# Attention and mixture of experts on eight cores: head rows moved by halves, tokens loaded later, and small work moved between engines

### What does this kernel compute?

```python
# per batch: x is 256 tokens x 128, 16 heads of 8, rotary part of 32
c_kv = x @ W_kv_down
k_rope = rotary(c_kv @ W_k_rope);  q_rope = rotary(x @ W_q_rope)
k, v, q = heads(c_kv @ W_k_up), heads(c_kv @ W_v_up), heads(x @ W_q)
scores = (q . k + q_rope . k_rope) / sqrt(8 + 32)     # the rotary term is the same for all heads
w = softmax(causal(scores))
x = layernorm(x + (w . v) @ W_o)
probs = softmax(x @ Wg);  top 2 of 8 experts, weights renormalised to a sum of 1
y = sum over experts of weight * (gelu(x @ Wu[e]) @ Wd[e])
x = layernorm(x + gelu(x @ W1) @ W2 + y)
```

### What was edited?

Head rows are moved by halves of the heads (the weights' columns are ordered for it), with the two sides of the high part in one transfer; some of these transfers are issued by ScalarE. The tokens and the rows of ones are loaded later. The rotary copies of batches 0 and 1 go to ScalarE except one half; rounding for batches 0 and 1 goes to VectorE. The maxima are transposed once and split into high and low part afterwards. Both layer norms are applied by ScalarE, from a scale and a shift that GpSimd makes. Gates are made by GpSimd. The gap of the two best logits is made once, and the logits are read from PSUM without a copy. The orders of all engines are new.

```diff
+SPREAD_DMA = []
+SPREAD_HEADS = [[(0, NH // 4)] if n in SPREAD_DMA else [(0, NH // 2), (NH // 2, NH)] for n in range(NB)]
...
 ACT_ORDER = """
-    attn_hi:0:0 copy_xT:0:0 load_wide:0:0 attn_hi:0:1 copy_ckv:0:0 copy_xT:1:0 attn_hi:0:2 copy_xT:2:0
-    copy_hi_qk:0:0 copy_ckv:1:0 round_rope:0:0 load_wide:0:1 wide_hi:0:0 copy_hi_qk:1:0 place_values:1:0
...
+    attn_hi:0:0 copy_xT:0:0 attn_hi:0:1 copy_ckv:0:0 copy_xT:1:0 copy_hi_qk:0:0 stack_heads:0:2 copy_xT:2:0
+    attn_hi:0:2 copy_ckv:1:0 load_wide:0:0 copy_xT:3:0 copy_ckv:2:0 copy_hi_qk:1:0 stack_heads:1:2 copy_ckv:3:0
+    spread_rope:0:0 place_values:0:0 copy_hi_qk:2:0 load_wide:0:1 place_values:1:0 wide_hi:0:0 spread_rope:1:0
+    copy_hi_qk:3:0 copy_max:0:0 wide_hi:0:1 load_wide:0:2 spread_rope:1:1 copy_max:0:1 exp_group:0:0
...
+    gelu:3:5 gelu:3:6 gelu:3:7 gelu:3:8 norm2:2:0 norm2:3:0 norm2:3:1
 """
 DVE_ORDER = """
...
+    attn_lo:0:0 split_x:0:0 attn_lo:0:1 split_ckv:0:0 split_x:1:0 split_qk:0:0 rotate:0:0 split_x:2:0
+    split_ckv:1:0 attn_lo:0:2 round_rope:0:0 split_rope:0:0 rotate:1:0 split_qk:1:0 split_ckv:2:0 split_ckv:3:0
+    round_rope:1:0 split_rope:1:0 spread_rope:0:1 reduce_max:0:0 split_qk:2:0 reduce_max:0:1 reduce_max:0:2
...
+    reduce_max:3:11 wide_lo:0:5 split_max:3:0 normalise:0:0 normalise:1:0 split_attnT:0:0 residual:0:0
...
 SP_ORDER = """
-    load_ones:0:0 load_tokens:0:0 stack_heads:0:0 stack_heads:0:1 stack_heads:1:0 stack_heads:1:1
-    stack_heads:2:0 stack_heads:2:1 stack_max:0:0 stack_max:0:1 stack_max:1:0 stack_heads:3:0 stack_heads:3:1
+    stack_heads:0:0 stack_heads:0:1 stack_heads:0:3 stack_heads:1:0 stack_heads:1:1 load_ones:0:0
+    stack_heads:1:3 stack_heads:2:0 stack_heads:2:2 stack_heads:2:3 stack_heads:2:1 load_tokens:0:0
+    stack_max:0:0 stack_max:0:1 stack_heads:3:1 stack_heads:3:3 stack_max:1:0 stack_heads:3:0 stack_heads:3:2
     stack_max:2:0 stack_max:3:0 store:0:0 store:1:0 store:2:0 store:3:0 store:3:1
 """
...
+        def spread_steps(engine_copy, engine, done):
+
+
+            def spread_rope(n, part):
+                stack_free(engine, n)
+                engine.wait_ge(*made["round_rope", n, 0])
+                engine.wait_ge(*made["split_rope", n, 0])
+                first, end = SPREAD_HEADS[n][part]
+                row = rope_rows[:, n % 2].rearrange("p s t -> p (s t)")
+                engine_copy(
+                    stacks[0:ROPE_ROWS, n % ST_BUFS, first:end].rearrange("p h s t -> p h (s t)"),
+                    row.unsqueeze(1).to_broadcast([ROPE_ROWS, end - first, 2 * T])).then_inc(done, 1)
...
-            def stack_heads(n, part):
+            def stack_heads(n, j):
 
                 stack_free(engine, n)
+                half, part = divmod(j, 2)
                 engine.wait_ge(*[(act_qk_hi, n + 1), (dve_qk_lo, 2 * (n + 1))][part])
                 rows = [slice(at, at + HD) for at in range(ROPE_ROWS, MAX_ROWS, HD)]
+                of = qk[half * P // 2:(half + 1) * P // 2, n % 2]
+                to = stacks[:, n % ST_BUFS, half * NH // 2:(half + 1) * NH // 2]
                 if part == HI:
-                    for side, slot in enumerate([Q_HI, K_HI]):
-                        engine.dma_start(stacks[rows[0], n % ST_BUFS, :, side, :], qk[:, n % 2, slot, :]
-                                         ).then_inc(st_heads[n][part], 16)
+                    engine.dma_start(to[rows[0]], of[:, Q_HI:K_HI + 1:K_HI - Q_HI, :]).then_inc(st_heads[n][half], 16)
                 else:
                     for group, slot in [(1, Q_HI), (2, Q_LO)]:
 
-                        engine.dma_start(stacks[rows[group], n % ST_BUFS].rearrange("p h s t -> p h (s t)"),
-                                         qk[:, n % 2, slot:slot + 2, :].rearrange("p s t -> p (s t)")
-                                         ).then_inc(st_heads[n][part], 16)
+                        engine.dma_start(to[rows[group]].rearrange("p h s t -> p h (s t)"),
+                                         of[:, slot:slot + 2, :].rearrange("p s t -> p (s t)")
+                                         ).then_inc(st_heads[n][half], 16)
...
             def max_group(n, g, bank):
 
-                if g == 0:
-
-                    for part in (HI, LO):
-                        pe.wait_ge(st_heads[n][part], HEADS_STACKED[part])
...
+                if g % HALF == 0:
+                    pe.wait_ge(st_heads[n][g // HALF], HEADS_STACKED)
+                if n == 0 and g == 0:
+                    pe.wait_ge(pool_consts, 2)
+                if len(SPREAD_HEADS[n]) == 2:
+                    if g % HALF == 0:
+                        pe.wait_ge(*made["spread_rope", n, g // HALF])
...
-            def round_max(n, j):
...
             def split_max(n, j):
...
+                at, rows = FIRST_PIECE[n] + j, NH // MAX_PIECES[n]
+                dve.wait_ge(act_max, at + 1)
+                low_part(max_rows[LO][0:rows, at, :], max_rows[HI][0:rows, at, :],
+                         bank_of["transpose_max", n, j][0:rows, 0:T], 1.0, dve_max_lo)
...
+            def norm2(n, j):
+                tiles = range(j * NT // LAST_PARTS[n], (j + 1) * NT // LAST_PARTS[n])
+                act.wait_ge(pool_shift2, n * NT + tiles.stop)
+                for t in tiles:
+                    act.activation(tokens[:, n, t, :], tokens[:, n, t, :], ACT.Identity, bias=shift[1][:, n, t:t + 1],
+                                   scale=rstd[1][:, n, t:t + 1]).then_inc(act_norm2, 1)
...
-            def norm2(n, j):
+            def deviation2(n, j):
                 tiles = slice(j * NT // LAST_PARTS[n], (j + 1) * NT // LAST_PARTS[n])
...
                 for t in range(tiles.start, tiles.stop):
-                    pool.tensor_scalar(tokens[:, n, t, :], tokens[:, n, t, :], mean_var[1][:, n, t, 0:1],
-                                       rstd[1][:, n, t:t + 1], ALU.subtract, ALU.mult).then_inc(pool_norm2, 1)
+                    pool.tensor_scalar(shift[1][:, n, t:t + 1], mean_var[1][:, n, t, 0:1], rstd[1][:, n, t:t + 1], -1.0,
+                                       ALU.mult, ALU.mult).then_inc(pool_shift2, 1)
+
+            def gate_experts(n, j):
+                pool.wait_ge(act_gap, 2 * (n + 1))
+                pool.tensor_scalar(gate[:, n, :, :], half_tanh[:, n, :, :], 1.0, 0.5 / W_SCALE, ALU.add, ALU.mult
+                                   ).then_inc(pool_gate, 1)
...
```

More of the change, by code:

```diff
@@ L124 @@
+    down:3:6@4 down:3:7@6 down:3:8@1
 """
 ACT_ORDER = """
[L126 to L130 removed]
@@ new lines @@
+    exp_group:1:2 copy_av:0:0 exp_group:1:3 load_wide:0:5 exp_group:1:4 exp_group:1:5 copy_max:2:0 exp_group:1:6
+    exp_group:1:7 exp_group:1:8 exp_group:1:9 exp_group:1:10 exp_group:1:11 wide_hi:0:4 wide_hi:0:5
+    exp_group:2:0 place_values:3:0 exp_group:2:1 exp_group:2:2 exp_group:2:3 exp_group:2:4 copy_av:1:0
+    copy_max:3:0 exp_group:2:5 exp_group:2:6 exp_group:2:7 exp_group:2:8 exp_group:2:9 exp_group:2:10
+    exp_group:2:11 copy_attnT:0:0 exp_group:3:0 exp_group:3:1 exp_group:3:2 copy_attnT:1:0 copy_av:2:0
@@ new lines @@
+    spread_rope:3:0 split_max:2:0 spread_rope:3:1 reduce_max:3:0 reduce_max:3:1 reduce_max:3:2 reduce_max:3:3
+    reduce_max:3:4 reduce_max:3:5 reduce_max:3:6 reduce_max:3:7 reduce_max:3:8 reduce_max:3:9 reduce_max:3:10
+    reduce_max:3:11 wide_lo:0:5 split_max:3:0 normalise:0:0 normalise:1:0 split_attnT:0:0 residual:0:0
+    moments1:0:0 variance1:0:0 split_attnT:1:0 normalise:2:0 split_x1:0:0 residual:1:0 moments1:1:0
+    variance1:1:0 top_values:0:0 top_experts:0:0 split_attnT:2:0 pick_experts:0:0 residual:2:0 split_hidden:0:0
@@ new lines @@
+    moments1:2:0 variance1:2:0 add_expert:0:0 split_hidden:0:2 normalise:3:0 add_expert:0:1 split_x1:1:0
+    add_expert:0:2 split_hidden:0:3 split_attnT:3:0 top_values:1:0 top_experts:1:0 pick_experts:1:0
+    add_expert:0:3 add_expert:0:4 add_expert:0:5 split_hidden:0:6 split_x1:2:0 split_hidden:0:7 split_hidden:1:0
+    add_expert:0:6 add_expert:0:7 split_hidden:1:1 add_expert:0:8 moments2:0:0 variance2:0:0 add_expert:1:0
+    add_expert:1:1 add_expert:1:2 add_expert:1:3 residual:3:0 split_hidden:1:6 moments1:3:0 add_expert:1:4
@@ L287, in build_layer @@
         rstd = [sb(f"rstd{norm}", [P, NB, NT]) for norm in range(2)]
+        shift = [sb(f"shift{norm}", [P, NB, NT]) for norm in range(2)]
         x1T = parts("x1T", [P, NB, T])
-        logits = sb("logits", [P, NB, NT, NE])
         top = sb("top", [P, NB, NT, 8])
         top_at = sb("top_at", [P, NB, NT, 8], U32)
-        gap = sb("gap", [P, NB, NT, 2])
+        gap = sb("gap", [P, NB, NT])
         half_tanh = sb("half_tanh", [P, NB, NT, 2])
@@ L309, in build_layer @@
         ld_ones = sem("ld_ones")
-        st_heads = [[sem(f"st_heads{n}_{part}") for part in (HI, LO)] for n in range(NB)]
+        st_heads = [[sem(f"st_heads{n}_{half}") for half in range(2)] for n in range(NB)]
         st_spread = [sem(f"st_spread{n}") for n in range(NB)]
@@ L392, in build_layer @@
```

(130 more changed lines are left out.)

253 lines of the change are left out of this document (113 added, 140 removed).

### Where does the old version spend its time?

How to read it: one execution, slowest core, us unless ns; L and a number is a source line. 1 busy time by engine, 2 the same in 40 slices (tenths; PEclk the granted TensorE clock), 3 DMA queues, 4 the chain that set the end, 5 groups by cost and what they waited for, 6 DMA issues and landing times.

```text
span 149.5 us, 3893 instructions; the slowest of 8 cores (145.4 to 149.5 us)
## 1 busy us (share of the span) xinstructions
PE 121.5 (81%) x1480; PEld 91.1 (61%) x1480; DVE 114.1 (76%) x294; ACT 91.9 (61%) x194; POOL 95.8 (64%) x137
## 2 busy tenths in 40 slices
PE   6855009769899899779999899797999999999920
PEld 4433006545464456346746587695999999999810
DVE  0479927599999999937957668699659898988840
ACT  3467720221668948943687789972999939857000
POOL 7224840040167892992376999691899979995944
PEclk9999755899999999969999999999999999999995
DMA  5986750065030451000000000000000010100101
GB/s 119 210 226 157 154 107 27 7 147 59 7 110 0 105 93 24 8 0 0 4 2 2 4 0 4 2 0 7 0 0 4 0 39 0 35 4 2 39 0 35
DMA packets 6590, 6.53 MB, mean 44 GB/s; under 512 B 460, under 2 KB 5676, under 8 KB 6572
## 3 DMA queue, kind: packets, MB, share of 16 engines
q1 hardware_dynamic: 5564, 3.86, 13.0%
q10 hardware_dynamic: 1008, 2.43, 6.0%
HBM read 4.12 MB, written 0.52 MB: 31 GB/s over the span
## 4 chain that ended last, share of the span: by engine, by line
PE 36%; DVE 25%; POOL 19%; issue 8%; ACT 4%; DMA 4%; SPq 1%; POOLq 1%; DVEq 0%; ACTq 0%
PE banks L562 18%; POOL probs L899 7%; DVE neg_max L983 7%; PE banks L633 6%; DVE tokens L1104 5%; PE banks L629 4%; PE avbank L676 4%; DMA xT_in<-x_turned 4%; POOL tokens L911 3%; DVE stacks L975 3%; PE banks L657 2%; ACT probs L824 2%; POOL rstd L920 2%; POOL tokens L924 2%; POOL hid_lo L432 2%
## 5 line engine op out<-in xcount | busy, mean ns | idle before, releaser
L983 DVE TENSOR_REDUCE neg_max<-banks 128x2 f32<-128x512 f32 (+1 forms) x48 | 29.9, 681 | 7.0 <-PE banks L633 7.0
L899 POOL TENSOR_SCALAR_AFFINE_SELECT probs<-probs 128x256 f32<-128x256 f32 (+1 forms) x48 | 25.5, 556 | 12.4 <-ACT probs L824 11.9
L432 POOL TENSOR_TENSOR hid_lo<-wide_in,hid_hi 128x512 f16<-128x512 f32 x23 | 27.6, 1226 | 5.6 <-ACT wide_in L856 5.6
L824 ACT ACTIVATE probs<-banks 128x512 f32<-128x512 f32 x48 | 25.6, 599 | 6.5 <-PE banks L657 6.5
L855 ACT ACTIVATE hid_hi<-banks 128x512 f16<-128x512 f32 x36 | 23.2, 644 | 5.8 <-PE banks L562 5.7
L629 PE MATMUL banks<-causal,ident_bf 128*128 128x256 bf16 (+1 forms) x48 | 16.9, 352 | 11.8 <-issue 9.1
L562 PE MATMUL banks<-wide_hi,hid_hi 128*128 128x128 f16 x144 | 25.2, 219 | 0.6 <-POOL hid_lo L432 0.5
L562 PE MATMUL banks<-wide_lo,hid_hi 128*128 128x128 f16 x144 | 25.2, 219 | 0.0
L562 PE MATMUL banks<-wide_hi,hid_lo 128*128 128x128 f16 x144 | 25.2, 219 | 0.0
L1104 DVE SCALAR_TENSOR_TENSOR tokens<-banks,gates,tokens 128x128 f32<-128x128 f32 x64 | 19.4, 344 | 5.6 <-PE banks L562 3.9
L856 ACT ACTIVATE wide_in<-banks 128x512 f32<-128x512 f32 x36 | 23.4, 651 | 0.0
(11 more groups left out here) (130 smaller groups left out, 269.7 us busy)
## 6 DMA issues: line engine op xcount, KB each, us to landing
wide_in<-w_up ACTq DMA_DIRECT2D x3, 384.0 KB, 8.0
wide_in<-w_down ACTq DMA_DIRECT2D x3, 384.0 KB, 3.5
stacks<-qk SPq DMA_DIRECT2D x8, 128.0 KB
xT_in<-x_turned SPq DMA_DIRECT2D x4, 128.0 KB, 5.5
tokens<-x SPq DMA_DIRECT2D x1, 512.0 KB, 12.9
stacks<-qk SPq DMA_DIRECT2D x8, 64.0 KB
out<-tokens SPq DMA_DIRECT2D x3, 128.0 KB, 1.9
rope<-rope_tables SPq DMA_DIRECT2D x1, 256.0 KB, 5.0
```

Of the source, the lines that this page charges most:

```text
L432: engine.tensor_tensor(hid[LO][:, e, :], hid_full[:, e, :], hid[HI][:, e, :], ALU.subtract).then_inc(semaphores["split_hidden"], 1)
L824: act.activation(probs[:, g, :], bank_of["score_group", n, g], ACT.Exp, scale=SCORE_SCALE).then_inc(act_exp, 1)
L899: pool.affine_select(out=block_of, in_=block_of, compare_op=ALU.is_ge, fill=0.0, base=0, pattern=[[0, heads], [1, P]], channel_multiplier= ...
L983: dve.tensor_reduce(maxima(n)[:, t, piece, HI, first:first + nh], bank_of["max_group", n, g].rearrange("p (h k) -> p h k", h=nh), AX_X, AL ...
```

### How long did it take before?

| | before |
|---|---|
| median of 3 runs | 151.27 us (151.12 to 151.59) |
| profiled execution | 151.3 us; span of the slowest core 149.5 us |
| busy TensorE / VectorE / ScalarE / GpSimd | 121.5 / 114.1 / 91.9 / 95.8 us |
| VectorE busy, 30 to 60 us | 29.16 of 30 us |
| TensorE busy, 10 to 20 and 20 to 30 us | 2.44 and 6.80 of 10 us, granted clock 0.83 and 0.65 |
| TensorE busy, 100 to 140 us | 39.05 of 40 us |

### What did the forecast say?

The prediction took transfer waits to bound the opening, then VectorE's queue, then TensorE. Gains of 5 (start), 1 (VectorE's stretch) and 2 us (end) made 8 us: 151.3 to 143.3 us, between 139.5 and 147.5 us.

### Faster or slower?

Change in run time: -4.7%.

The changed kernel takes 144.86 us (median of 4 runs, 143.36 to 145.89), the kernel before 151.43 us beside it. The ratio is 0.953, with a 95% interval of 0.941 to 0.964. The profiled execution is the quickest of the four: 143.4 us, with a span of 141.4 us on the slowest core, against 149.5 us before. Ratios and their intervals leave out executions in a slower state of the cores and medians do not, so a ratio can differ from the quotient of two medians.

The account below looks back on a forecast made before the run.

Parts of the forecast that it names:

- The largest term: Opening: first max group moves from 22.3 to about 17 us once head rows go ahead of the tokens; 5 us gained.
- what is left is the head rows of batch 0, which stand in SyncE's queue behind the 512 KB of tokens: Opening: the 9.13 us wait before the first max group comes from tokens that take 12.9 us to land.
- ScalarE's rotary copy ends near 17 us and becomes the new last wait: Opening: half of batch 0's rotary copies, at most 4.4 us on ScalarE from near 12.5 us, then holds the first max group.
- VectorE's stretch: About 30 to 60 us, VectorE's queue the limit: rounding of maxima leaves the path, part given back; 1 us gained.
- Norms on ScalarE: End of the kernel: short shifts and ScalarE replace GpSimd's normalisation ahead of last hidden splits and stores; about 2 us gained.
- The middle: Stretch where TensorE is the limit: gates leave VectorE there, and nothing was counted for them.
- the gates: They leave VectorE while TensorE is the limit; counted as nothing.
- The strongest way to a slower kernel: Three ScalarE rotary copies, 13 us together, ahead of first row maxima and exponentials; later norms delay gelus: 153 us; slower 0.04.

### Why was the prediction right in its time and wrong in its main reason?

The time was forecast at 143.3 us (139.5 to 147.5), 8 us less than before; it is 144.86 us, 6.6 less. The range holds it, but that the sum came out is luck. The largest term was given to the wrong part of the change, and a cost of about 4 us that the prediction did not see was made up for by gains that it had not counted.

**Main cause.** The kernel starts earlier because the head rows of batch 0 are there earlier. Moving them by halves of the heads is enough for that: put into the kernel before by itself (with the two sides of the high part in one transfer), it takes the time to 147.55 us (the kernel before took 150.65 to 153.22 us beside it, one run of 163 us aside), a ratio of 0.968 (0.960 to 0.976), the span from 149.5 to 145.6 us and the first max group from 22.28 to 17.92 us. From the issue of the last head transfer that this group needs to its start, 8.8 us pass in the kernel before and 5.6 us with halves (medians of the eight cores). The new orders help by a second way: they issue the first head transfer 1.6 us earlier. With whole rows in the changed kernel the first max group therefore still comes at 18.6 us in that median, against 21.1 before and 17.7 changed, and the kernel takes 147.04 us.

**The step that failed: "what is left is the head rows of batch 0, which stand in SyncE's queue behind the 512 KB of tokens".** The 9.13 us of idle time were rightly given to the head rows, and wrongly to what stood ahead of them. With the tokens loaded late and nothing else changed, the first max group came at 21.77 us instead of 22.28 (21.0 and 21.1 in the median of the cores), and the kernel took 154.32 us, no quicker than before. What holds the group is the transfer of the head rows itself: whole rows moved at 53 to 63 GB/s, by which the 0.393 MB of a batch take some 7 us (an estimate). The step went by exclusion and by a landing time (12.9 us) alone. The queue of the kernel before shows when the transfers were issued:

```profile
4.50 0.40 SPq L534 DMA_DIRECT2D tokens<-x  x1
10.07 1.77 SPq L484 DMA_DIRECT2D stacks<-qk  x2
11.89 1.42 SPq L489 DMA_DIRECT2D stacks<-qk  x2
```

Issued at 4.50 us, the tokens had landed at about 17.4 us, 5 us before the wait ended. That sum could have been made from the trace of before.

**The late tokens cost about 4 us in the changed kernel, which the prediction did not see.** With the tokens in front again the changed kernel takes 140.26 us; with them behind the row maxima, 139.94 us. That is 4.6 us less in the median and 3.5 us in the traced span. At the place where the change puts them, they are issued 2.4 us ahead of the first row maxima on the same queue and land at about 35.5 us, and the first score group idles for 4.19 us until 36.24 us. The forecast asked when the tokens are first read and when they would leave, not what is issued right behind them.

**"ScalarE's rotary copy ends near 17 us and becomes the new last wait": held.** It began at 14.28 us, later than the 12.5 that were assumed, took 3.61 us (at most 4.4 was said), ended at 17.9 us, and TensorE waited 0.18 us for it. The start moved by 4.25 us where 5 was forecast.

**VectorE's stretch: 1 us forecast, 0.95 us measured, but that is a net.** From the first max group up to the last row maximum the stretch is 51.8 us before, 50.9 after, and 47.5 with the tokens in front: 4.3 us gained by all the rest of the change, of which the late tokens take 3.4 back. Halves alone give nothing within this stretch (52.3 us). (VectorE was busy for 29.16 of 30 us from 30 to 60 us in the kernel before; that is 97%, where the prediction says about 98%.) How much of the 4.3 us is the rounding of maxima, the rotary copies on ScalarE or the new orders, no run here tells apart.

**Norms on ScalarE were counted at the end alone: 2 us forecast there, 0.7 us measured** (0.5 before the last down product, 0.2 after it). On the last tile, 0.81 us on GpSimd became 0.26 us there and 0.50 us on ScalarE, in the same chain; and when GpSimd's splits no longer stood ahead of the last down products, VectorE's adding of the experts, eight times 0.71 us, was next.

**The middle was counted at nothing, and 2.1 us were gained there.** From the last row maximum to the last up product the kernel took 62.4 us before and takes 60.2 now; TensorE's idle time in it went from 2.4 to 0.2 us. With both norms back on GpSimd the changed kernel takes 148.91 us, 4 us more; this stretch is then 64.3 us long, and GpSimd's norms and hidden splits stand in the chain. So the norms on ScalarE are worth more in the middle than at the end. That the stretch is then longer than before would fit the gates, 2.7 us that GpSimd now makes and that the prediction took as free; no run shows it, as none moved the gates alone.

**The strongest way to a slower kernel** was that the rotary copies on ScalarE hold up the first row maxima. They were held up, a little: their transposition started at 24.64 us and ScalarE copied them at 27.72, after a rotary copy that ended at 25.5 and a wait of 1.68 us for head rows of batch 1. The same copy came at 27.89 us with the tokens in front, in a kernel of 140.26 us. So it did not outweigh the gain, and the 4.19 us of idle time are not its doing; what it costs by itself no run shows.

Roughly, by parts: 4 to 5 us gained by the halves in the kernel before, about 4 gained by the norms on ScalarE and about 4 lost by the place of the tokens, both in the changed kernel. Parts need not add up: undoing the halves in the changed kernel cost 2.2 us in the median (intervals overlap) and 3.7 us in the traced span, since its orders bring the start forward as well. About 2 us are left for the remaining parts, which no run takes singly.

### What carries over to other kernels?

When an engine waits for a transfer, ask first whether the transfer is itself slow: its bytes over its own rate, with the share of the transfer engines that it keeps busy. If so, wait for the part that is needed first; a shorter queue in front of it gave nothing here. Before a large load is moved to a "free" place, look at what is issued just behind it on the same queue: here 8 KB that the critical engine waited for came late, and the time was about 4 us longer, while the load in its old place cost nothing that a run shows. And when work is moved on and off an engine at once, read the two moves together in the stage that the engine limits.

### What did the runs show of the hardware?

Transfers within SBUF from 128 partitions to 8 moved 53 to 63 GB/s while 0.56 to 0.67 of the transfer engines were busy; from 64 partitions to 8, two halves in turn, it was 98 GB/s at a share of 0.54 in the kernel before with halves alone, and 51 to 68 GB/s in the changed kernel. The 512 KB of tokens took 6.1 us to land when issued at 4.05 us in the changed kernel with tokens in front, 12.9 us when issued at 4.50 us in the kernel before, and 9.8 us when issued at 25.70 us, among head rows and wide weights. The same copy of 96 x 4096 half-precision elements took 3.61 us on ScalarE and 1.22 us on VectorE. After TensorE had idled for 4.19 us its granted clock stood at 0.50, the lower of its two levels (1.2 GHz), in the windows from 36 to 40 us; with the tokens in front it stood at 0.50 from 34 to 36 us as well, after an idle time of only 1.31 us and 0.23 us of work between 32 and 33 us. Six matmuls of the first score groups took 1.44 and 1.40 us in the two kernels, so for these groups the tokens' place changed the wait and not the clock.
